# The experts' third down chunk on all 128 partitions, its spare rows zeroed once, instead of on 96

## The chip, the cores and the metric

The kernel runs on one core of a Trainium2 chip. The metric is the device time of one execution in microseconds (us), and of several executions their median.

## What is computed

The input x has 4 x 512 = 2048 tokens (rows) of width D = 512. Two layers follow one another, each with a residual:

```python
x = x + _L0_xattn_ref(_layernorm(x), itok, ctx, ctx, ctx)     # a token's expert is one of 4, by its id
x = x + _L0_ffn_ref(_layernorm(x), router, w_up_gate, w_down, shared_w_up_gate, shared_w_down)

# inside _L0_ffn_ref, with E, K, I, J = (8, 2, 352, 1408)
gate_up = jnp.einsum('ecd,edm->ecm', buf, w_up_gate)          # buf: E x C x 512, C = 640 slots an expert
gate, up = jnp.split(gate_up, [I], axis=-1)
h = jax.nn.silu(gate) * up
out_buf = jnp.einsum('eci,eid->ecd', h, w_down)
```

The routed part sends each token to its two best of eight experts, weights the two results by a softmax and adds them. The shared part is the same gated product with inner width J = 1408 for all tokens. The inner width of a routed expert, I = 352, is what the change is about: it is two chunks of 128 and one of 96.

## The kernel before

**Numbers.** All large products run in float32r. Each operand is split into a high and a low part (HI, LO), and a product is three matmul passes: LO x HI, HI x LO, HI x HI (`PASSES`). ScalarE (ACT) copies the high part (`copy_hi`, L572), VectorE (DVE) subtracts it to get the low part (`copy_lo`, L743), and the sums gather in PSUM.

**Stages.** First the small experts of the first layer, a tile of 128 tokens at a time (`pe_step`, L1252). Then the shared expert: 11 inner chunks j times 4 blocks b of 512 tokens, each with a gate and an up product (L1316) and a down product (`down_block`, L1347) whose result DVE adds to the block's four token tiles in `acc` (`add_down`, L958). Then the 8 routed experts. For an expert e, TensorE runs six units u, made of a half h of its 640 slots (256, then 384) and a chunk c: `up_unit` (L1429) makes gate and up, 12 matmuls each. `down_unit` (L1442) makes the down product of one tile t of 128 slots: three passes over three chunks, nine matmuls of 512 columns, the third chunk with `0:CH[2]` = 96 rows of weights and activations. In the last expert `early_down` and `late_down` run the first two chunks of a tile apart from the third.

**Memory.** `dn_w` (split down weights, two expert buffers) and `a3_t` (split gated activations of the experts) lie in `area_b`, where the transposed input of the shared expert, `h2_t`, lay before: one quarter of the area for each block b. So the experts' operands can be written as soon as the shared expert's last up product has read the block. `a3_t`'s third chunk lies in block 2's quarter.

**Order.** Every engine runs its own list, written out by hand, and waits on semaphores that count. `s_u` counts finished up products of the shared expert; the last four of them, for blocks 0 to 3, are `NBLK - NB + 1` to `NBLK`. `s_add` counts DVE's adds. GpSimd (POOL) issues most DMAs. Around the change its list is: `load_g(0)`, `store_block(0)`, `store_block(1)`, `load_g(1)`, `store_block(2)`, `store_block(3)`, then a wait for the landing of all 16 stores (`s_out`), then the experts. `store_block(b)` (L526) writes the four tiles of block b to the output with an indirect DMA each, after DVE's last add to that tile. `load_g(e)` (L505) fetches an expert's five input tiles with ordinary DMAs. The first thing of each expert on POOL is `gather_out(e)` (L512), which fetches output rows for `weighted` (L1157) to add to. TensorE runs `down_block(NJ - 1, NB - 1)`, its last of the shared expert, and goes straight on into `pe_expert(0, True, False)`.

Of the kernel before, what the change touches and what calls it, by code (L numbers as in the profile page):

```python
# [25 lines left out]
F32 = mybir.dt.float32  # L26
# [3 lines left out]
P = 128  # L30
HI, LO = 0, 1
# [5 lines left out]
def after(eng, sem, count):  # L37

    if not isinstance(count, int) or count > 0:
        eng.wait_ge(sem, count)  # L40
# [18 lines left out]
def routed_block_program(nc, x, ids, ctx_w, router, w_ug, w_dn, sh_ug, sh_dn, out):  # L59
# [13 lines left out]
    CH = [P, P, I - 2 * P]  # L73
    NC = len(CH)
    NB = 4
# [4 lines left out]
    NBLK = NJ * NB  # L80
# [17 lines left out]
    with ExitStack() as ctx:  # L98
# [3 lines left out]
        def sem(name):  # L102
            return ctx.enter_context(nc.semaphore(name))
# [19 lines left out]
        dn_w = area_b[:, 0:6144].rearrange("p (b c h n) -> p b c h n", b=2, c=NC, h=2)  # L123
        a3_t = area_b[:, 6144:9984].rearrange("p (c h n) -> p c h n", c=NC, h=2)
# [55 lines left out]
        def acc_tile(u):  # L180
            return acc[:, home(u // BT)][:, u % BT]
# [68 lines left out]
        ps = ctx.enter_context(nc.psum_tensor("ps", [P, 8, 512], F32))  # L250
# [32 lines left out]
        s_g, s_u, s_sl, s_mul = sem("gate_ready"), sem("up_ready"), sem("silu2_ready"), sem("gated2_ready")  # L283
# [16 lines left out]
        s_g3, s_u3, s_sl3, s_mul3 = sem("gate3_ready"), sem("up3_ready"), sem("silu3_ready"), sem("gated3_ready")  # L300
        s_ah3, s_al3, s_d3, s_y3 = sem("a3_hi"), sem("a3_lo"), sem("down3_ready"), sem("rows3_ready")
        s_put = sem("rows3_stored")

        block = ctx.enter_context(nc.Block(no_gpsimd_drain=True))

# [102 lines left out]
        def _(pool):  # L408
# [90 lines left out]
            def load_g(e, tiles):  # L499

                for t in tiles:
                    if e == 0:
                        pool.wait_ge(s_gst[t], 64 * E)
                    after(pool, s_t3, (e - 1) * CT + t + 1)
                    pool.dma_start(g_in[:, t, 0:D], g_rows[e * CT + t]).then_inc(s_gin[t], 16)  # L505

            def gather_out(e):

                after(pool, s_put, 16 * CT * e)
                for t in range(CT):  # L510
                    w = e * CT + t
                    pool.indirect_dma_start(out_new[:, t], None, of,  # L512
                                            bass.IndirectOffsetOnAxis(ap=get2[:, w:w + 1], axis=0),
                                            bounds_check=T - 1, oob_is_err=False).then_inc(s_oin[t], 16)

            def store_out(e, t):
                w = e * CT + t
                pool.wait_ge(s_y3, w + 1)
                pool.indirect_dma_start(of, bass.IndirectOffsetOnAxis(ap=put2[:, w:w + 1], axis=0),  # L519
                                        out_new[:, t], None, bounds_check=T - 1, oob_is_err=False).then_inc(s_put, 16)  # L520

            def store_block(b):

                for t in range(b * BT, (b + 1) * BT):
                    pool.wait_ge(s_add, NBLK * BT - NT + t + 1)
                    pool.indirect_dma_start(of, bass.IndirectOffsetOnAxis(ap=tok_i[:, t:t + 1], axis=0),  # L526
                                            acc_tile(t), None, bounds_check=T - 1, oob_is_err=False).then_inc(s_out, 16)

            def pool_expert(e):
                if e > 0:  # L530
                    for t in range(HALF[1][0], CT):
                        store_out(e - 1, t)
                gather_out(e)
                if e + 2 < E:
                    load_g(e + 2, (0, 1, 2))
                for t in range(CT):
                    pool.wait_ge(s_oin[t], 16 * (e + 1))
                for t in range(*HALF[0]):
                    store_out(e, t)
                if e + 2 < E:  # L540
                    load_g(e + 2, (3, 4))
# [12 lines left out]
                pick_rows(w)  # L554
            load_g(0, range(CT))
            store_block(0)
            store_block(1)
            load_g(1, range(CT))
            store_block(2)
            store_block(3)  # L560
            pool.wait_ge(s_out, 16 * NT)
            for e in range(E):
                pool_expert(e)
# [644 lines left out]
        def _(pe):  # L1208
# [23 lines left out]
            for j in range(NT):  # L1232
                mm = pe.matmul(ps[:, 5, 0:2 * (GT + 1)], pick1[:, j, :], vals1[:, j].rearrange("p w c -> p (w c)"),
                               start=(j == 0), stop=(j == NT - 1))
# [151 lines left out]
            for j in range(ROUTING):  # L1386
                for b in range(NB):
# [14 lines left out]
                    if n == 12:  # L1402
# [4 lines left out]
                                  start=True, stop=True).then_inc(s_cnt2, 1)  # L1407
# [10 lines left out]
            def up_unit(e, u):  # L1418
                h, c = u // NC, u % NC
                v, m, t0, t1 = e * 6 + u, CH[c], HALF[h][0], HALF[h][1]  # L1420
                n = (t1 - t0) * P
                after(pe, s_tl3, e * CT + t1)
                for g, read, signal in ((0, s_sl3, s_g3), (1, s_mul3, s_u3)):
                    after(pe, s_ul, (NJ + e * NC + c) * 2 + g + 1)
                    after(pe, read, v)
                    i = 0
                    for w, a in PASSES:
                        for k in range(KD):
                            mm = pe.matmul(ps[0:m, g, 0:n], up_w[:, c, g, w, k, 0:m],  # L1429
                                           g_t[:, e % 2, a, k, t0 * P:t1 * P],  # L1430
                                           start=(i == 0), stop=(i == 3 * KD - 1))
                            i += 1
                    mm.then_inc(signal, 1)

            def down_part(e, t, chunks):

                h = 0 if t < HALF[0][1] else 1
                after(pe, s_al3, e * 6 + h * NC + chunks[-1] + 1)
                after(pe, s_dl, NJ + (e + 1) * NC)
                for a, w in PASSES:  # L1440
                    for c in chunks:
                        mm = pe.matmul(ps[:, 2 + t % 4, :], a3_t[0:CH[c], c, a, t * P:(t + 1) * P],  # L1442
                                       dn_w[0:CH[c], e % 2, c, w, :], start=(a == LO and c == 0),
                                       stop=(a == HI and w == HI and c == NC - 1))
                return mm

            def down_unit(e, t):
                after(pe, s_y3, e * CT + (t == 4))
                down_part(e, t, range(NC)).then_inc(s_d3, 1)
# [6 lines left out]
            def pe_expert(e, first, last):  # L1456
                for u in range(6):
                    up_unit(e, u)
                    if u == 0 and not first:
                        down_unit(e - 1, 2)  # L1460
                        down_unit(e - 1, 3)
                    if u == 1 and not first:
                        down_unit(e - 1, 4)
                    if 3 <= u < 5:
                        down_unit(e, u - 3)

            pe_expert(0, True, False)
            with pe.Fori(1, E - 1) as e:
                pe_expert(e, False, False)
# [2 lines left out]
            def early_down(t):  # L1472
                after(pe, s_y3, (E - 1) * CT + t - 3)
                down_part(E - 1, t, range(NC - 1))

            def late_down(t):
                down_part(E - 1, t, range(NC - 1, NC)).then_inc(s_d3, 1)
# [28 lines left out]
```

## Time and profile before

| | us |
|---|---|
| median of 3 runs (783.35 to 784.95) | 784.53 |
| the profiled execution | 783.39 |
| its span, first to last instruction | 781.3 |
| TensorE matmuls busy | 764.7 |
| DVE, POOL, ACT busy | 512.8, 253.7, 228.0 |
| sent by DMA | 107.19 MB, mean 137 GB/s |

The times are of whole executions; the profile is of one of them. PE is TensorE's matmuls, PEld its weight loads, which run beside them. Matmuls overlap, so a duration is longer than the distance from one start to the next, and a group's time is best divided by its count.

### The profile page before, as it was taken

What the parts mean: (1) busy time and instruction counts of PE and PEld (TensorE: products, weight loads), DVE (VectorE), ACT (ScalarE), POOL (GpSimd) and SP (SyncE); (2) the same over time, 40 slices, a digit from 0 to 9 for tenths busy, and PEclk for the clock granted to TensorE, in tenths of its full rate; (3) what the DMA queues carried; (4) which work ended last, traced back from release to release, by engine and by line L of the source; (5) the groups of instructions that cost most, each with busy time, mean ns of one, the idle gap of its engine ahead of it and who ended that gap; (6) DMA issues with size and microseconds to landing.
All of it is one profiled execution on the core that took longest, in us unless ns stands there. A gap on an engine that the chain in (4) does not pass through costs nothing.

```text
span 781.3 us, 12764 instructions
## 1 busy us (share of the span) xinstructions
PE 764.7 (98%) x3884; PEld 653.1 (84%) x3885; DVE 512.8 (66%) x940; ACT 228.0 (29%) x422; POOL 253.7 (32%) x325
## 2 busy tenths in 40 slices
PE   6899999989999999999999999999999999999997
PEld 6688888767788888888888888889999999999996
DVE  7788899875365876754554545786766666757632
ACT  4222333322121321112212122334343433433411
POOL 2555543200062000144433000175354343453432
PEclk9999999999999999999999999999999999999999
DMA  8432662771101101099998100257665755756422
GB/s 281 125 118 98 176 155 83 201 191 34 40 4 46 41 0 42 19 239 264 244 275 217 52 16 25 84 211 247 200 187 166 220 162 166 219 151 214 129 69 79
DMA packets 99120, 107.19 MB, mean 137 GB/s; under 512 B 20398, under 2 KB 76718, under 8 KB 99088
## 3 DMA queue, kind: packets, MB, share of 16 engines
q0 software_dynamic: 18896, 57.72, 23.8%
q1 hardware_dynamic: 80192, 49.07, 22.4%
q8 instruction: 16, 0.26, 0.1%
q14 instruction: 16, 0.13, 0.1%
HBM read 75.16 MB, written 35.28 MB: 141 GB/s over the span
## 4 chain that ended last, share of the span: by engine, by line
PE 92%; DVE 3%; DMA 2%; POOL 1%; issue 1%; ACT 0%; SPq 0%; DVEq 0%; POOLq 0%; ACTq 0%
PE ps L1316 29%; PE ps L1429 22%; PE ps L1347 15%; PE ps L1252 11%; PE ps L1442 10%; PE ps L1242 2%; PE ps L1225 1%; PE ps L1358 1%; DVE area_b L743 1%; DMA rows<-xh_rows 1%; DMA acc<-in_ctx 1%; DVE ps L869 1%; PE ps L1374 0%; POOL acc L445 0%; DMA xh_rows<-rows,put 0%
## 5 line engine op out<-in xcount | busy, mean ns | idle before, releaser
L1316 PE MATMUL ps<-area_b,area_a 128*128 128x512 f32 x1032 | 242.1, 390 | 2.6 <-ACT area_b L572 2.3
L1316 PEld LDWEIGHTS ps<-area_b,area_a 128*128 128x128 f32 x1032 | 193.1, 188 | 44.2 <-ACT area_b L572 2.7
L1429 PE MATMUL ps<-area_a 128*128 (+5 forms) x1152 | 173.6, 308 | 0.0
L1429 PEld LDWEIGHTS ps<-area_a 128*128 128x128 f32 (+1 forms) x1152 | 168.2, 180 | 5.6
L1347 PE MATMUL ps<-area_a 128*128 128x512 f32 x528 | 127.0, 389 | 0.0
L1347 PEld LDWEIGHTS ps<-area_a 128*128 128x128 f32 x528 | 99.0, 188 | 21.0 <-DVE area_a L743 0.4
L1252 PE MATMUL ps<-area_a,area_b 128*128 x456 | 114.7, 400 | 1.8 <-ACT area_b L572 1.0
L958 DVE TENSOR_TENSOR acc<-acc,ps 128x512 f32<-128x512 f32 x176 | 115.0, 683 | 0.0
L988 DVE TENSOR_TENSOR gated<-gated,ps 128x512 f32<-128x512 f32 x44 | 30.2, 687 | 119.9 <-PE ps L1316 119.8
L1252 PEld LDWEIGHTS ps<-area_a,area_b 128*128 128x128 f32 x456 | 82.8, 188 | 19.3 <-issue 2.7
L1442 PE MATMUL ps<-area_b 128*128 (+2 forms) x360 | 88.8, 395 | 0.0
L495 POOL DMA_INDIRECT rows<-xh_rows,pos x40 | 41.0, 1024 | 134.8 <-DVE ve L1099 85.8
L519 POOL DMA_INDIRECT out_x<-acc,put x40 | 42.0, 1051 | 119.1 <-DVE acc L1157 83.4
L1442 PEld LDWEIGHTS ps<-area_b 128*128 128x128 f32 (+1 forms) x360 | 66.9, 189 | 13.0
L648 ACT ACTIVATE gated<-ps 128x512 f32<-128x512 f32 x44 | 26.3, 598 | 139.0 <-PE ps L1316 139.0
L1147 DVE TENSOR_TENSOR gated<-gated,ps 128x256 f32<-128x256 f32 (+3 forms) x48 | 23.1, 482 | 51.1 <-PE ps L1429 51.1
L743 DVE TENSOR_TENSOR area_a<-raw_u,area_a 128x512 fp32r<-128x512 f32 (+1 forms) x68 | 43.0, 661 | 20.4 <-ACT area_a L572 19.6
L572 ACT ACTIVATE area_a<-gated 128x512 fp32r<-128x512 f32 x44 | 27.8, 633 | 97.4 <-DVE gated L988 96.4
L512 POOL DMA_INDIRECT acc<-out_x,get x40 | 42.4, 1060 | 27.1 <-DMA out_x<-acc,put 14.7
L572 ACT ACTIVATE area_b<-gated 128x256 fp32r<-128x256 f32 (+3 forms) x48 | 22.6, 471 | 93.6 <-DVE gated L1147 91.9
L572 ACT ACTIVATE area_b<-ps 128x512 fp32r<-128x512 f32 x54 | 31.4, 597 | 63.4 <-PE ps L1242 50.9
L526 POOL DMA_INDIRECT out_x<-acc,tok_i x16 | 17.0, 1061 | 83.2 <-DVE acc L958 80.1
(160 smaller groups left out, 689.5 us busy)
## 6 DMA issues: line engine op xcount, KB each, us to landing
g_rows<-rows SPq DMA_DIRECT2D x160, 64.0 KB, 3.3
rows<-g_rows POOLq DMA_DIRECT2D x40, 256.0 KB, 5.5
raw_u<-in_L_ffn_w_up_gate SPq DMA_DIRECT2D x32, 256.0 KB, 4.0
raw_u<-n_L_ffn_shared_w_up_gate SPq DMA_DIRECT2D x22, 256.0 KB, 3.6
acc<-in_ctx SPq DMA_DIRECT2D x4, 1024.0 KB, 9.0
acc<-xh_rows SPq DMA_DIRECT2D x4, 1024.0 KB, 5.6
raw_d<-in_L_ffn_w_down SPq DMA_DIRECT2D x16, 256.0 KB, 4.8
acc<-xh_rows SPq DMA_DIRECT2D x12, 256.0 KB, 4.7
```

Source lines behind the costliest of these rows:

```text
L495: pool.indirect_dma_start(g_in[:, t], None, half_rows, bass.IndirectOffsetOnAxis(ap=pos2[:, w:w + 1], axis=0), bounds_check=2 * T - 1, oob ...
L512: pool.indirect_dma_start(out_new[:, t], None, of, bass.IndirectOffsetOnAxis(ap=get2[:, w:w + 1], axis=0), bounds_check=T - 1, oob_is_err= ...
L519: pool.indirect_dma_start(of, bass.IndirectOffsetOnAxis(ap=put2[:, w:w + 1], axis=0), out_new[:, t], None, bounds_check=T - 1, oob_is_err= ...
L572: act.activation(dst, src, ACT.Copy).then_inc(signal, 1)
L743: dve.tensor_tensor(dst, src, hi.bitcast(F32), ALU.subtract).then_inc(signal, 1)
L958: dve.tensor_tensor(y, y, ps[:, 2 + t, :], ALU.add).then_inc(s_add, 1)
L988: dve.tensor_tensor(gated[:, b % 2], gated[:, b % 2], ps[:, 1, :], ALU.mult).then_inc(s_mul, 1)
L1252: mm = pe.matmul(ps[:, bank, :], lhs[:, a, k, :], area_a[:, bass.ds(e * (2 * KD * D) + (b * KD + k) * D, D)], start=(n == 0), stop=(n == 3 ...
L1316: mm = pe.matmul(ps[:, g, :], weights[:, g, w, k, :], h2_t[:, b, m, k, :], start=(i == 0), stop=(i == 3 * KD - 1))
L1347: mm = pe.matmul(ps[:, 2 + t, :], a2_t[:, b % 2, a, t * P:(t + 1) * P], sh_d[:, w, :], start=(i == 0), stop=(i == 2))
L1429: mm = pe.matmul(ps[0:m, g, 0:n], up_w[:, c, g, w, k, 0:m], g_t[:, e % 2, a, k, t0 * P:t1 * P], start=(i == 0), stop=(i == 3 * KD - 1))
L1442: mm = pe.matmul(ps[:, 2 + t % 4, :], a3_t[0:CH[c], c, a, t * P:(t + 1) * P], dn_w[0:CH[c], e % 2, c, w, :], start=(a == LO and c == 0), s ...
```

## The change

Rows 96 to 127 of the third chunk are set to zero, in both buffers of `dn_w` and in `a3_t`, by three memsets on POOL. No other write of the kernel reaches these rows afterwards. The down product of the experts then takes all three chunks with 128 rows. A new semaphore, `s_zero`, counts the memsets, and TensorE waits for all three before expert 0.

```diff
+        s_zero = sem("short_chunk_zeroed")
...
+            def zero_rows(b, part):
+
+                pool.wait_ge(s_u, NBLK - NB + b + 1)
+                pool.memset(part.bitcast(F32), 0.0).then_inc(s_zero, 1)
+
...
             load_g(0, range(CT))
             store_block(0)
+            zero_rows(0, dn_w[CH[2]:P, 0, 2])
             store_block(1)
+            zero_rows(1, dn_w[CH[2]:P, 1, 2])
             load_g(1, range(CT))
             store_block(2)
             store_block(3)
+            zero_rows(2, a3_t[CH[2]:P, 2])
             pool.wait_ge(s_out, 16 * NT)
...
-                        mm = pe.matmul(ps[:, 2 + t % 4, :], a3_t[0:CH[c], c, a, t * P:(t + 1) * P],
-                                       dn_w[0:CH[c], e % 2, c, w, :], start=(a == LO and c == 0),
+                        mm = pe.matmul(ps[:, 2 + t % 4, :], a3_t[:, c, a, t * P:(t + 1) * P],
+                                       dn_w[:, e % 2, c, w, :], start=(a == LO and c == 0),
...
+            pe.wait_ge(s_zero, 3)
             pe_expert(0, True, False)
```

Two places in the order of instructions matter. On POOL, around the end of the shared expert, stood (L505 is `load_g`, L526 `store_block`, L512 `gather_out`):

```order
L505 DMA rows<-g_rows 128x512 [waits picked_rows_stored4]
L526 DMA out_x<-acc,tok_i 2048x512 [waits acc_added] x8
L505 DMA rows<-g_rows 128x512 [waits g_transposed] x5
L526 DMA out_x<-acc,tok_i 2048x512 [waits acc_added] x8
L512 DMA acc<-out_x,get 128x512 [waits output_written]
```

and in the changed kernel, where these lines are L506, L527 and L513, stands:

```order
L506 DMA rows<-g_rows 128x512 [waits picked_rows_stored4]
L527 DMA out_x<-acc,tok_i 2048x512 [waits acc_added] x4
L533 MEMSET area_b 32x1024 [waits up_ready]
L527 DMA out_x<-acc,tok_i 2048x512 [waits acc_added] x4
L533 MEMSET area_b 32x1024 [waits up_ready]
L506 DMA rows<-g_rows 128x512 [waits g_transposed] x5
L527 DMA out_x<-acc,tok_i 2048x512 [waits acc_added] x8
L533 MEMSET area_b 32x1280 [waits up_ready]
L513 DMA acc<-out_x,get 128x512 [waits output_written]
```

The first two memsets follow the stores of blocks 0 and 1, and the third follows all sixteen stores. On TensorE, the step from the shared expert's last down product (L1356, before L1347) into expert 0's first up product (L1438, before L1429) now reads:

```order
L1356 MATMUL ps<-area_a 128x512 [waits acc_added]
L1356 MATMUL ps<-area_a 128x512 x2
L1438 MATMUL ps<-area_a 128x256 [waits up_w_lo,g_lo,short_chunk_zeroed]
L1438 MATMUL ps<-area_a 128x256 x11
L1438 MATMUL ps<-area_a 128x256 [waits up_w_lo]
```

Its first up matmul has one wait more; the rest of TensorE's list keeps its order.

## Rows read from the trace of the kernel before

**Rows 1.** The page, part 1: busy time of each engine.
```profile
PE 764.7 (98%) x3884; PEld 653.1 (84%) x3885; DVE 512.8 (66%) x940; ACT 228.0 (29%) x422; POOL 253.7 (32%) x325
```
**Rows 2.** The page, part 4: the chain that ended last, by line.
```profile
PE ps L1316 29%; PE ps L1429 22%; PE ps L1347 15%; PE ps L1252 11%; PE ps L1442 10%; PE ps L1242 2%; PE ps L1225 1%; PE ps L1358 1%; DVE area_b L743 1%; DMA rows<-xh_rows 1%; DMA acc<-in_ctx 1%; DVE ps L869 1%; PE ps L1374 0%; POOL acc L445 0%; DMA xh_rows<-rows,put 0%
```
**Rows 3.** Windows of the routed experts: length, then each engine's busy time.
```profile
524.30:540.00 15.70, 15.70 (x111) 15.25 (x110) 11.22 (x22) 6.15 (x14) 10.24 (x11) 1.00 0.68 231
540.00:777.00 237.00, 237.00 (x1405) 218.59 (x1403) 147.00 (x253) 84.92 (x181) 95.44 (x104) 1.00 0.55 169
```
**Rows 4.** Groups by shape, the down product: busy us, mean ns of one.
```profile
L1442 PE MATMUL ps<-area_b 128*128 x180 | 56.5, 395 | 0.0
...
L1442 PE MATMUL ps<-area_b 96*128 x90 | 35.6, 396 | 0.0
```
**Rows 5.** The chain in order of time: start, length, what, how many.
```profile
499.88 2.72 PE ps L1316 x12
...
537.40 2.10 PE ps L1442 x9
...
770.94 4.15 PE ps L1442 x18
```
**Rows 6.** POOL's timeline: start, length, what, idle time before it.
```profile
509.55 0.97 POOL L526 DMA_INDIRECT out_x<-acc,tok_i  x1 [0.30 <-issue]
512.96 1.33 POOL L526 DMA_INDIRECT out_x<-acc,tok_i  x1 [2.43 <-DVE acc L958]
...
517.54 0.97 POOL L526 DMA_INDIRECT out_x<-acc,tok_i  x1 [0.30 <-issue]
518.50 2.76 POOL L505 DMA_DIRECT2D rows<-g_rows  x5
...
530.77 0.97 POOL L526 DMA_INDIRECT out_x<-acc,tok_i  x1 [0.30 <-issue]
534.45 1.05 POOL L512 DMA_INDIRECT acc<-out_x,get  x1 [2.71 <-DMA out_x<-acc,tok_i]
```
**Rows 7.** DVE's timeline around the end of the shared expert.
```profile
519.03 0.69 DVE L988 TENSOR_TENSOR gated<-gated,ps 128x512 f32<-128x512 f32 x1 [1.61 <-PE ps L1316]
...
523.32 2.47 DVE L958 TENSOR_TENSOR acc<-acc,ps 128x512 f32<-128x512 f32 x4
...
527.68 0.42 DVE L1147 TENSOR_TENSOR gated<-gated,ps 128x256 f32<-128x256 f32 x1 [1.25 <-PE ps L1429]
```
**Rows 8.** TensorE's timeline: the first up matmuls of expert 0.
```profile
524.54 12.86 PE L1429 MATMUL ps<-area_a 128*128 128x256 f32 x96
```
**Rows 9.** Groups by shape on POOL: its memsets of 128 rows.
```profile
L414 POOL MEMSET ident<- 128x128 f32 x1 | 0.2, 204 | 0.3 <-POOLq L1496 0.3
...
L422 POOL MEMSET restart<- 128x64 f32 x1 | 0.1, 143 | 0.0
```
**Rows 10.** ACT's timeline: an operation that waited for DVE's of 519.03.
```profile
519.75 0.63 ACT L572 ACTIVATE area_a<-gated 128x512 fp32r<-128x512 f32 x1 [2.91 <-DVE gated L988]
```
**Rows 11.** Windows at the end; behind POOL's busy time the granted clock.
```profile
777.00:781.30 4.30, 0.16 (x1) 0.00 (x0) 0.75 (x1) 0.00 (x0) 1.94 (x2) 0.80 0.29 108
...
777.20:779.50 2.30, 0.00 (x0) 0.00 (x0) 0.75 (x1) 0.00 (x0) 1.73 (x2) 1.00 0.53 201
779.50:781.30 1.80, 0.00 (x0) 0.00 (x0) 0.00 (x0) 0.00 (x0) 0.21 (x1) 0.51 0.02 0
```
**Rows 12.** Window at the start, L1225 on PE alone: length, busy, clock.
```profile
6.70:11.40 4.70, 4.70 (x22) 1.00 1.03 389
```
**Rows 13.** Groups by shape, L1225, from 6.6 to 11.4 and from 13.65 to 15.2 us.
```profile
L1225 PE MATMUL ps<-ident,acc 128*128 128x128 f32 x22 | 5.0, 423 | 2.5 <-DMA acc<-in_ctx 2.5
...
L1225 PE MATMUL ps<-ident,acc 128*128 128x128 f32 x16 | 2.0, 276 | 0.0
```
**Rows 14.** Groups by shape, 524.3 to 533 us: up matmuls of 256 columns.
```profile
L1429 PE MATMUL ps<-area_a 128*128 128x256 f32 x48 | 5.9, 283 | 0.0
```
**Rows 15.** TensorE's waits after 60 us: in total, times, longest.
```profile
PE ps L1316 <- ACT area_b L572: 2.3, 1, 2.3
```

## The prediction

> **What bounds the kernel now.** The page comes first. TensorE is busy for 764.7 of 781.3 us, 98% of the span, and no other engine is above 66% [rows 1]. The chain that ended last agrees: its first six lines are all PE, and L1442, the expert down product that the change edits, is 10% [rows 2]. So a gain must come out of TensorE's own time, and any new wait of TensorE is paid in full unless it is given back. The windows tell whether it could be: from 524.3 to 540 us TensorE is busy for 15.70 of 15.70 us, and from 540 to 777 us for 237.00 of 237.00 [rows 3]. The experts have no idle time of TensorE in which a delay could vanish.
>
> The profiled execution took 783.39 us, of which 781.3 are the span and 2.1 lie around it. The median of the three runs, 784.53, is 1.14 above it. I add the sum to both and forecast the median. A difference under 0.2% (1.6 us) I count as no change, since a measurement of this kernel can hardly tell less.
>
> **Part 1, the arithmetic: little to win.** The edit gives the third chunk of the expert down product 128 rows in place of 96. Does a 96-row matmul take less time or more? The groups by shape show 395 and 396 ns for one matmul of either height [rows 4]. Durations overlap, so the distance from start to start is what counts: in the chain, nine down matmuls (128, 128, 96 rows, three times over) take 2.10 us, or 0.233 us each [rows 5]. Shared-expert matmuls with the same 512 columns and never a change of height take 2.72 us for 12, or 0.227. Near the end, where the heights stand in long runs (12 matmuls of 128, then 6 of 96), 18 down matmuls take 4.15 us, or 0.231 [rows 5]. So a full chunk costs nothing, and the constant changes of height in the nine may cost a few ns. Bounds: nothing, if 0.233 belongs to these operands whatever their height; 360 x (0.233 - 0.227) = 2.2 us at most. The edit can't reach beyond the undisturbed pitch, so I take the middle, since the row with few changes lies between: **-1.2 us**, with ends 0 and -2.2.
>
> The Trainium skill has a rule for this place ("TensorEngine Tiling (Array Packing)", "Key Properties"): changing the tiling mode drains the engine. If a step from 128 to 96 rows were such a change, each would expose the gap between a duration and a distance, 395 - 233 = 162 ns, some 240 times, and the edit would win nearly 39 us. The nine in 2.10 us exclude it here: they contain five such steps, and at 0.227 each they leave 0.06 us over, no room for one drain.
>
> **Part 2, the new wait: where the time goes.** The first matmul of expert 0 now waits for all three memsets. The third stands on POOL behind store_block(3), so ask when POOL gets there. Its timeline [rows 6] shows a queue that lags: store_block(0) and (1) end at 510.52 and 518.51, load_g(1) runs to 521.26, and then eight indirect stores follow back to back, about 0.97 us each with 0.30 between them. The last starts at 530.77 and ends at 531.74. They aren't held by data: the last four adds of DVE run from 523.32 to 525.79 [rows 7]. It is POOL's own pace, and in the kernel before nobody cares, since TensorE passes from the shared expert into expert 0 at 524.54 [rows 8].
>
> Now the memsets, which POOL hasn't run in this size before. Its rows for small ones read 143 ns for 128x64 and 204 ns for 128x128 [rows 9]: 61 ns for 64 more elements in a row, 0.95 ns per element. From there 128x1024 would be 204 + 896 x 0.95 = 1.05 us, and 1280 columns 1.30 us. If instead the total number of elements counted, 32x1024 is twice 128x128 (0.41 us), and 32x1280 is 0.51 us. The two rows differ in length alone, so they don't decide. I take the first reading: it needs only more of the same, while the second needs 32 rows to be shared out over lanes that serve 128.
> - Memset 1 lands at 510.5, in the 2.43 us in which POOL waits for DVE ahead of 512.96 [rows 6]: nothing. Without that cover it would be 1.05 more.
> - Memset 2 stands at 518.5 in front of load_g(1), and everything behind it is back to back: +1.05.
> - Memset 3 follows the last store: +1.30.
> - Passing on a semaphore: ACT starts 0.03 us after the DVE operation that it waits for (519.03 + 0.69 = 519.72 against 519.75 [rows 7, 10]); with one for TensorE's refill I take 0.1.
>
> The wait opens at 531.74 + 1.05 + 1.30 + 0.1 = 534.19, and TensorE, which was to start at 524.54, is late by **+9.65 us**. With memsets by total size it is 531.74 + 0.41 + 0.51 + 0.1 - 524.54 = 8.2 us, the lower end.
>
> The Trainium skill ("GPSIMD Engine Reference", "Instruction dispatch") gives each core of POOL its own 16 partitions, so that 32 rows keep two cores at work and the length of a row sets the time. No row here shows that, and the sum stands on the slope of the rows.
>
> Who waits behind it? All 72 up matmuls of expert 0's first half, with ACT and DVE, which run on them; they use the pause to finish conversions. load_g(1) is 1.05 later, and DVE's turn_g(1, 0), which follows those adds, may wait for it; the stall covers that, and without the stall it would eat the 1.25 us that DVE idles ahead of 527.68 [rows 7]. POOL's gather_out(0) goes from 534.45 [rows 6] to about 536.8, but its reader moves 9.65 us, so it gains slack. Nothing on TensorE is saved later: it was never idle there [rows 3].
>
> **Part 3, the clock.** A pause of nearly 10 us leads TensorE out of its fast level. The profile shows a fall at the very end: TensorE has 0.16 us of work left at 777.00; from 777.2 to 779.5 the granted clock reads 1.00, and from there to the end 0.51, which is the 1.2 GHz level [rows 11]. So 2.3 us of idleness were enough there, and 9.65 are four times that. What coming back costs, the start shows. The clock column reads 1.00 there too, but the durations tell otherwise: the transposes of L1225 take 423 ns each in the first stretch and 22 of them fill 4.70 us, 0.214 apart; the same operation later takes 276 ns [rows 12, 13]. TensorE had been idle for 2.5 us before that stretch [rows 13] and worked without a break from 6.70 to about 11.5, 4.8 us, before it was fast. In expert 0's first half a matmul of 256 columns costs 0.120 us (48 in 5.9 [rows 14]); at the low level as wide a stream as the transposes' would cost about 0.214. In 4.8 us of it 22 get done, which the fast level does in 2.7: **+2.1 us**. Bounds: nothing, if it comes back at once, and 4.2, if the slow stretch lasts twice as long.
>
> The rule in the Trainium skill that speaks against this change is the same one ("TensorE: Matmul & The Clock Gate", "The HAM clock gate"): an idle array is throttled to 1.2 GHz and has to earn 2.4 GHz by working. By that rule the trace agrees, with 423 against 276 ns.
>
> **The sum.** +9.65 + 2.1 - 1.2 = +10.55 us: 783.39 becomes 793.9 for the profiled execution, and the median 784.53 becomes **795.0 us**, 1.3% slower.
>
> **The rivals.**
> - *The clock stays or is back at once.* For: the clock column shows no low stretch between the start and 777 us. Against: TensorE's longest idle time after 60 us is 2.3 us [rows 15], so it was never tried. It gives 795.0 - 2.1 = 792.9. Chance 0.08.
> - *The wait costs more*: memsets of twice the price (+2.35), as might be if rows that start at partition 96 are served in more than one go. For: POOL has no memset of part of the rows to compare. Against: the small ones scale with the row. 795.0 + 2.35 = 797.4. Chance 0.07.
> - *The wait is met in time, and the even pitch wins.* Place: the wait in front of expert 0. If POOL had finished its stores before TensorE arrives, no stall and no fall of the clock would be left, and the time would be 784.53 - 1.2 = 783.3, at best 782.3. It decides at one point: the third memset would have to end by 524.4, so the last store by 523.1, 8.6 us earlier than the trace has it. In the trace the adds that it waits for end at 525.79, after that point, so even an instant POOL would be late. Chance 0.02.
> - *It changes nothing*, because stall and gain come out smaller than 1.6 us together. Even an instant POOL behind the last add would need about 2.7 us (525.79 + 1.30 + 0.1 - 524.54), so only a clock that stays and the full gain of 2.2 lead there. Chance 0.02.
>
> **How the numbers follow.** My forecast has 0.81. Its ends are 784.53 + 8.2 + 0 - 2.2 = 790.5 and 784.53 + 9.65 + 4.2 = 798.4, but all costs at one end is unlikely. From 792.0 to 798.0 the range holds most of it, the rival with a steady clock and the one with dear memsets; a tenth on either side is left out. Slower by over 0.2%: 0.96; within: 0.02; faster: 0.02.
>
> **What the changed profile would show.** (a) TensorE's waits: one new one, of some 9.5 us, at the first up matmul of expert 0, released by POOL. (b) POOL's timeline: a memset of about 1.05 us before 512.96, one between store_block(1) and load_g(1), one of about 1.30 after the last store. (c) A granted clock near 0.5 from some 2 us into the pause to about 4.8 us after its end; up matmuls there at over 400 ns. (d) Nine down matmuls in less than 2.10 us, near 2.07; 2.10 would say that height is nothing. (e) From the first up matmul of expert 0 to the end of the span 257.7 us: the 256.8 of before (781.3 - 524.54), 2.1 more for the clock and 1.2 less for (d). The prediction is wrong if TensorE doesn't wait at the joint, if the pause is under 8 us, or if a second wait appears among the experts.

## The result, and the profile after

The changed kernel takes 794.67 us (median of 5 executions, 792.52 to 795.23) against 784.53 before: ratio 1.0126, 95% interval 1.0115 to 1.0138. It is 1.3% slower, where 795.0 was forecast (range 792.0 to 798.0). Its profiled execution took 793.46 us with a span of 791.7, so 10.4 us more of span than before.

[rows 15] show the one long wait of TensorE in the kernel before. In the changed kernel there are two (who waited for whom, us in total, times, longest):

```profile
PE ps L1438 <- POOL area_b L533: 9.0, 1, 9.0
...
PE ps L1325 <- ACT area_b L581: 2.3, 1, 2.3
```

The new one is on POOL's memset, at the first up matmul of expert 0. The other is the old one. POOL's timeline in the changed kernel, to be read beside [rows 6]:

```profile
509.99 0.97 POOL L527 DMA_INDIRECT out_x<-acc,tok_i  x1 [0.30 <-issue]
511.00 0.95 POOL L533 MEMSET area_b<- 32x1024 f32 x1
513.40 1.34 POOL L527 DMA_INDIRECT out_x<-acc,tok_i  x1 [1.45 <-DVE acc L967]
...
518.93 1.00 POOL L533 MEMSET area_b<- 32x1024 f32 x1
519.83 2.77 POOL L506 DMA_DIRECT2D rows<-g_rows  x5
522.90 1.02 POOL L527 DMA_INDIRECT out_x<-acc,tok_i  x1 [0.30 <-DVE acc L967]
...
531.93 0.97 POOL L527 DMA_INDIRECT out_x<-acc,tok_i  x1 [0.31 <-issue]
532.88 1.21 POOL L533 MEMSET area_b<- 32x1280 f32 x1
535.63 1.07 POOL L513 DMA_INDIRECT acc<-out_x,get  x1 [1.54 <-DMA out_x<-acc,tok_i]
```

The first memset (511.00) lies in the gap in which POOL waits for DVE: the idle time ahead of 513.40 is 1.45 us where it was 2.43. The second pushes everything behind it. The third follows the last of sixteen stores. The chain that ended last passes through them and into TensorE:

```profile
531.93 0.97 POOL out_x L527
532.90 1.20 POOL area_b L533
534.10 0.04 issue
534.14 14.70 PE ps L1438 x96
548.84 2.08 PE ps L1451 x9
```

L1438 and L1451 are L1429 and L1442 of the kernel before. The 96 up matmuls, 12.86 us long in [rows 8], take 14.70; nine down matmuls take 2.08 where [rows 5] have 2.10. Four windows tell why the first are slow (length, then busy time of PE, PEld, DVE, ACT, POOL, then the granted clock, the DMA share and GB/s):

```profile
525.20:527.80 2.60, 0.00 (x0) 0.00 (x0) 1.67 (x3) 0.00 (x0) 1.98 (x3) 1.00 0.79 315
527.90:534.10 6.20, 0.00 (x0) 0.00 (x0) 0.00 (x0) 0.00 (x0) 5.08 (x5) 0.50 0.55 213
534.20:538.10 3.90, 3.90 (x18) 3.90 (x19) 0.00 (x0) 0.38 (x1) 2.07 (x2) 0.50 0.17 37
538.20:545.00 6.80, 6.80 (x58) 6.80 (x58) 4.90 (x10) 2.46 (x6) 4.19 (x5) 1.00 0.72 195
```

With no work the granted clock stays at 2.4 GHz until 527.8, is at 1.2 GHz for the rest of the pause and for the next 4 us of work, and then returns. In the slow 3.90 us 18 matmuls are under way, in the fast 6.80 us 58. The groups by shape from 534 to 538 us have the length of one of the slow ones, 422 ns where [rows 14] have 283:

```profile
L1438 PE MATMUL ps<-area_a 128*128 128x256 f32 x18 | 4.2, 422 | 9.0 <-POOL area_b L533 9.0
```

### The profile page after: what moved, and what is told of

Its sections match the earlier page's. It is cut to its first block, busy times and chain, and to the rows that moved or that the text cites. A ratio compares the mean times of both kernels' runs of the same rounds, so it can differ in the third digit from the quotient of the medians.

```text
span 791.7 us, 12767 instructions
## 1 busy us (share of the span) xinstructions
PE 766.0 (97%) x3884; PEld 654.8 (83%) x3885; DVE 512.9 (65%) x940; ACT 227.9 (29%) x422; POOL 256.5 (32%) x328
## 4 chain that ended last, share of the span: by engine, by line
PE 90%; DVE 3%; POOL 2%; DMA 2%; issue 2%; ACT 0%; SPq 0%; POOLq 0%; DVEq 0%; ACTq 0%
PE ps L1325 28%; PE ps L1438 22%; PE ps L1356 14%; PE ps L1261 11%; PE ps L1451 10%; PE ps L1251 2%; PE ps L1234 1%; PE ps L1367 1%; DVE area_b L752 1%; DMA rows<-xh_rows 1%; POOL out_x L527 1%; DMA acc<-in_ctx 1%; DVE ps L878 1%; PE ps L1383 0%; POOL acc L446 0%
## 5 line engine op out<-in xcount | busy, mean ns | idle before, releaser
L1438 PE MATMUL ps<-area_a 128*128 (+5 forms) x1152 | 175.5, 311 | 9.0 <-POOL area_b L533 9.0
L1438 PEld LDWEIGHTS ps<-area_a 128*128 128x128 f32 (+1 forms) x1152 | 169.8, 182 | 14.9 <-POOL area_b L533 9.4
L1356 PE MATMUL ps<-area_a 128*128 128x512 f32 x528 | 127.0, 389 | 0.0
L1356 PEld LDWEIGHTS ps<-area_a 128*128 128x128 f32 x528 | 99.0, 188 | 21.0 <-DVE area_a L752 0.4
L1451 PE MATMUL ps<-area_b 128*128 (+1 forms) x360 | 87.7, 392 | 0.0
L1451 PEld LDWEIGHTS ps<-area_b 128*128 128x128 f32 x360 | 66.4, 188 | 12.5
L513 POOL DMA_INDIRECT acc<-out_x,get x40 | 42.4, 1061 | 26.0 <-DMA out_x<-acc,put 14.7
L581 ACT ACTIVATE area_a<-raw_u 128x512 fp32r (+3 forms) x68 | 38.4, 599 | 17.9 <-PE ps L1325 17.1
```

What stands on the lines that cost most here:

```text
L513: pool.indirect_dma_start(out_new[:, t], None, of, bass.IndirectOffsetOnAxis(ap=get2[:, w:w + 1], axis=0), bounds_check=T - 1, oob_is_err= ...
L581: act.activation(dst, src, ACT.Copy).then_inc(signal, 1)
L1356: mm = pe.matmul(ps[:, 2 + t, :], a2_t[:, b % 2, a, t * P:(t + 1) * P], sh_d[:, w, :], start=(i == 0), stop=(i == 2))
L1438: mm = pe.matmul(ps[0:m, g, 0:n], up_w[:, c, g, w, k, 0:m], g_t[:, e % 2, a, k, t0 * P:t1 * P], start=(i == 0), stop=(i == 3 * KD - 1))
L1451: mm = pe.matmul(ps[:, 2 + t % 4, :], a3_t[:, c, a, t * P:(t + 1) * P], dn_w[:, e % 2, c, w, :], start=(a == LO and c == 0), stop=(a == HI ...
```

## The experiments

Ratios are against the kernel before on the same chip. Where a profile's span is compared, a short fall of the clock near 174.6 us, which some executions have and others not, is to be kept apart; it comes with the filling of the other wait, further down in this section.

**The third memset ahead of load_g(1).** Only its place in POOL's list changes.

```diff
             store_block(1)
             zero_rows(1, dn_w[CH[2]:P, 1, 2])
+            zero_rows(2, a3_t[CH[2]:P, 2])
             load_g(1, range(CT))
             store_block(2)
             store_block(3)
-            zero_rows(2, a3_t[CH[2]:P, 2])
```

> The change, but the third memset (a3_t's rows) stands ahead of load_g(1) instead of behind the last store. Theory (place in POOL's queue is the cost): it ends near 521.2, before TensorE arrives at 524.5, so there is no wait and no low clock, and only the evener pitch is left: 784.53 - 1.15 = 783.4 us, TensorE's waits as in the kernel before. Rival (the wait or the memsets themselves cost): some us above 784.5, with a wait of TensorE at the first up matmul of expert 0.

Measured: 782.89 us (12 executions), ratio 0.9981, interval 0.9972 to 0.9991. The POOL and TensorE timelines of this kernel:

```profile
519.64 2.09 POOL L533 MEMSET area_b<- 32x1024 f32 x2
521.65 2.76 POOL L506 DMA_DIRECT2D rows<-g_rows  x5
```
```profile
519.90 5.96 PE L1356 MATMUL ps<-area_a 128*128 128x512 f32 x24
525.70 12.86 PE L1438 MATMUL ps<-area_a 128*128 128x256 f32 x96
538.40 2.24 PE L1451 MATMUL ps<-area_b 128*128 128x512 f32 x9
```

The last two memsets end at 521.73, TensorE comes at 525.70 and doesn't wait, the up matmuls are back at 12.86 us. POOL's stores behind the memsets and the fetches of output rows come 3 to 4.5 us later than in [rows 6] (gather_out(0) at 538.97). Of this 1.16 us is the lateness of the whole execution, whose TensorE reaches expert 0 at 525.70 and not at 524.54. TensorE waits for none of it. The same work in another place turns 1.3% slower into 0.2% faster: the place in POOL's list was the cost.

**The third memset between the stores of blocks 2 and 3.**

```diff
             store_block(2)
+            zero_rows(2, a3_t[CH[2]:P, 2])
             store_block(3)
-            zero_rows(2, a3_t[CH[2]:P, 2])
```

> The change, but the third memset stands between store_block(2) and store_block(3). Theory (POOL's backlog, 1.28 us a store): four stores fewer ahead of it, so TensorE starts expert 0 at about 529.0 instead of 534.1, 5.1 us earlier: 794.67 - 5.1 = 789.6 us. The pause is then near 4 us; if the granted clock falls 2.7 us into it as in the changed kernel, coming back still costs 1.8 us; if it doesn't fall, 787.7. Rival (the pause is bound by something else than the stores, such as the landing of the output rows): 794.7, no change.

Measured: 788.62 us, ratio 1.0059 (1.0040 to 1.0079). TensorE's timeline:

```profile
529.32 14.38 PE L1438 MATMUL ps<-area_a 128*128 128x256 f32 x96 [3.88 <-POOL area_b L533]
```

Four stores fewer ahead of the memset bring TensorE's start from 534.14 to 529.32, 4.82 us earlier where 5.1 were expected; the stores, not the landing of rows, fill the pause. The median is 1.0 below the 789.6 expected. The up matmuls take 14.38 us, so this pause of 3.88 us costs nearly as much clock (14.38 - 12.86 = 1.52 us) as the one of 9.03. In this execution the granted clock fell at 529.2, only just ahead of TensorE's start, and came back at 532.6, 3.3 us into the work.

**Memsets and wait, with 96 rows.**

```diff
-                        mm = pe.matmul(ps[:, 2 + t % 4, :], a3_t[:, c, a, t * P:(t + 1) * P],
-                                       dn_w[:, e % 2, c, w, :], start=(a == LO and c == 0),
+                        mm = pe.matmul(ps[:, 2 + t % 4, :], a3_t[0:CH[c], c, a, t * P:(t + 1) * P],
+                                       dn_w[0:CH[c], e % 2, c, w, :], start=(a == LO and c == 0),
```

> The change's memsets and its wait with the down product on 96 rows as before. Theory (two separate terms): the wait in full, and the nine down matmuls back at 2.10 us: 794.67 + 1.15 = 795.8 us, busy time of the down product 88.8 us against 87.7. Rival (the 1.1 us came from somewhere else, such as another phase of the loops): 794.7, down product at 87.7.

Measured: 795.37 us, ratio 1.0134 (1.0113 to 1.0156). The interval holds the changed kernel's 1.0126 as well, so the time alone doesn't tell. The profile's groups do:

```profile
L1451 PE MATMUL ps<-area_b 128*128 (+2 forms) x360 | 88.8, 395 | 0.0
```

The down product is back at 88.8 us; in the changed kernel it is 87.7. The wait is there as well:

```profile
534.74 14.94 PE L1438 MATMUL ps<-area_a 128*128 128x256 f32 x96 [9.04 <-POOL area_b L533]
```

The two terms are separate. After the same pause the up matmuls take 14.94 us here and not 14.70: the clock costs 2.08 us in this execution, against 1.84 in the changed kernel's.

**Even rows alone.** The kernel before, with the third down chunk on 128 rows, no memset and no wait.

```diff
-                        mm = pe.matmul(ps[:, 2 + t % 4, :], a3_t[0:CH[c], c, a, t * P:(t + 1) * P],
-                                       dn_w[0:CH[c], e % 2, c, w, :], start=(a == LO and c == 0),
+                        mm = pe.matmul(ps[:, 2 + t % 4, :], a3_t[:, c, a, t * P:(t + 1) * P],
+                                       dn_w[:, e % 2, c, w, :], start=(a == LO and c == 0),
```

> The kernel before with the third down chunk on 128 rows and nothing else: no memset, no wait. Rows 96 to 127 hold what the shared expert left there, so the result is not the reference's; the work of TensorE is that of the changed kernel. Theory (even height evens the pitch): nine down matmuls in about 2.08 us instead of 2.10, down product busy 87.7 us instead of 88.8, 784.53 - 1.15 = 783.4 us. Rival (zeros in those rows make it, by their data): pitch stays at 0.233, 784.5.

Measured: 782.99 us (11 executions), ratio 0.9982 (0.9973 to 0.9991). Groups, then the chain:

```profile
L1442 PE MATMUL ps<-area_b 128*128 (+1 forms) x360 | 87.7, 392 | 0.0
```
```profile
537.61 2.08 PE ps L1442 x9
...
553.03 4.11 PE ps L1442 x18
```

Stale data in the 32 rows gives the same 87.7 us as zeros, so it is the height and not the data. It is also the gain of the early memset, to 0.1 us: there the memsets cost nothing that these runs can tell.

**Chunk outside, pass inside, 96 rows.**

```diff
-                for a, w in PASSES:
-                    for c in chunks:
+                for c in chunks:
+                    for a, w in PASSES:
```

> The kernel before (96 rows) with the down product's loops exchanged: chunk outside, pass inside, so the height changes twice in nine matmuls and not six times. Theory (each change of height disturbs the matmuls behind it): part of the gain, the pitch between 0.230 and 0.232, 784.53 - 0.6 = 783.9 us. Rival (matmuls of 96 rows are themselves slower): pitch stays at 0.233 on average, 784.5, with the longer steps behind the 96-row ones.

Measured: 783.93 us, ratio 0.9995 (0.9986 to 1.0004), which doesn't tell it from no change. The profile:

```profile
L1442 PE MATMUL ps<-area_b 128*128 (+3 forms) x360 | 88.3, 394 | 0.0
```
```profile
539.71 2.09 PE ps L1442 x9
...
555.16 4.14 PE ps L1442 x18
```

There are as many 96-row matmuls as before, and about half of the gain is there (88.8, 88.3, 87.7). So the rival, that 96-row matmuls are slow in themselves, falls; what costs is the change from one height to the other. The start times tell it step by step. This table is worked out from the traces: the mean distance in ns from the start of the n-th down matmul of a series to that of the next down matmul. "All 128" is the run with even rows alone. Steps 1 to 8 are means of 31 series, steps 9 to 11 of the eight series that are longer than nine.

```
n                          1    2    3    4    5    6    7    8    9    10   11
128 and 96 mixed (before)  231  234  234  233  230  233  235  232  233  233  232
all 128                    231  234  232  228  231  232  228  230  227  227  227
by chunk, 96               231  234  233  228  231  232  233  234  228  230  227
```

After it comes over from the up product, the even series is uneven for some eight steps and then settles at 227 ns. With a change of height at two of every three steps it doesn't settle; by chunk it follows the even one up to the sixth step, which is the change to 96 rows, and is thrown off again. The kernel before has a long run of each height too, in its last expert. There twelve 128-row matmuls are down at 226 to 227. The distances from each of the six 96-row matmuls behind them to the next are 233, 236, 228, 232, 231 and 227, and from the next six, of 128 rows again, 232, 236, 229, 232, 231 and 227. The short ones come down to 227 like the full ones. What in the engine does this no run here shows.

**The same order with even rows.** The early memset and the loops exchanged.

> The change with the third memset ahead of load_g(1), 128 rows everywhere, and the down product's loops exchanged as in the run by chunk. Theory (height is what disturbs): the order makes no difference once all heights are equal, pitch 0.2297 and time as the run with the early memset, 783.4 us. Rival (what disturbs is a change of chunk or pass): pitch lower than 0.2297 towards 0.227, up to 1 us less, 782.4.

Measured: 783.37 us, ratio 0.9977 (0.9960 to 0.9993); the down product is at 87.7 us again. Once heights are equal the order of the loops makes no difference.

**Idle matmuls in the pause, first attempt.**

```diff
+            for n in range(80):
+                pe.matmul(ps[:, 0, 0:P], ones[:, :], ones[:, :], start=True, stop=True)
             pe.wait_ge(s_zero, 3)
```

> The changed kernel with 80 idle matmuls (ones by ones, 128 columns, result unused) ahead of the wait, at 0.109 us each some 8.7 us, just less than the pause. Theory (of the 10.1 us, 1.8 are the clock): the granted clock stays at the high level through the pause, TensorE still starts expert 0 near 534.1, and its first 96 up matmuls take 12.86 us instead of 14.70: 794.67 - 1.84 = 792.8 us. Rival (the slow first matmuls come from their operands or from refilling, not from the clock): 794.7.

Measured: 801.17 us, ratio 1.0213 (1.0193 to 1.0233), 8.4 and 6.5 us above what the theory and its rival expected. TensorE's timeline shows why: 80 calls of a float32 matmul are 160 instructions, so that the filling was twice as long as meant and outlasted the pause.

```profile
525.89 18.03 PE L1477 MATMUL ps<-ones 128*128 128x128 f32 x160
```

From 525.8 to 543.6 the granted clock reads 1.00, so it stays up with work in the pause. The time says nothing on the theory.

**Idle matmuls in the pause, 38 of them.**

> The changed kernel with idle matmuls ahead of the wait, 38 calls and not 80, since the trace of the run before showed two instructions for each float32 call (160 of them, 18.0 us). 76 by 0.112 us are 8.5 us, inside the pause of 9.0. Theory (1.8 of the 10.1 us are the clock): high level throughout, expert 0 starts near 534, its first 96 up matmuls take 12.86 us and not 14.70: 794.67 - 1.84 = 792.8 us. Rival (they are slow for another reason): 794.7.

Measured: 793.22 us, ratio 1.0109 (1.0095 to 1.0124). TensorE's timeline, then a window of the pause, whose last figures are again the granted clock, the DMA share and GB/s:

```profile
525.07 8.65 PE L1477 MATMUL ps<-ones 128*128 128x128 f32 x76
534.24 12.96 PE L1438 MATMUL ps<-area_a 128*128 128x256 f32 x96 [0.52 <-POOL area_b L533]
```
```profile
524.50:534.00 9.50, 9.22 (x80) 8.91 (x78) 2.47 (x5) 0.00 (x0) 7.67 (x8) 1.00 0.65 251
```

TensorE still can't start expert 0 before 534.24, but the up matmuls take 12.96 us and not 14.70: 1.74 us come back, and the median falls by 1.45. The intervals of the two ratios overlap (1.0095 to 1.0124, and 1.0115 to 1.0138), so it is the trace and not the time that decides. The slow start of expert 0 is the clock, since operands, memsets and the end of the wait are as in the changed kernel.

**Filling the other wait.** In the profile with the early memset the clock also falls near the start of the shared expert:

```profile
165.00:174.60 9.60, 7.67 (x33) 5.78 (x32) 6.19 (x10) 3.48 (x6) 0.00 (x0) 1.00 0.67 147
174.60:178.00 3.40, 3.40 (x9) 2.63 (x8) 2.60 (x5) 0.16 (x1) 0.00 (x0) 0.50 0.82 229
```

It comes 1.5 us after the end of the wait for ACT that [rows 15] show with 2.3 us, and the 24 up matmuls there take 7.55 us, where the kernel before has 5.99 in its profile:

```profile
173.14 7.55 PE L1325 MATMUL ps<-area_b,area_a 128*128 128x512 f32 x24 [1.93 <-ACT area_b L581]
```

The edit puts eight matmuls of 512 columns, whose result nobody reads, into that wait (`keep_warm`, a helper that the kernel has already). It is made to the kernel with the early memset:

```diff
+                    if n == 3:
+                        pe.wait_ge(s_sl, n)
+                        keep_warm(0, 8)
                     if 0 < n < NB:
                         pe.wait_ge(s_tth, (n + 1) * BT)
```

> The change with the third memset ahead of load_g(1), and 8 idle matmuls of 512 columns in front of the shared expert's block n = 3, where TensorE waits 1.9 to 2.3 us for ACT. In many executions of every kernel the granted clock falls for 3.4 us just behind that wait (in the profile of the early memset from 174.6 us), which there made 24 up matmuls take 7.55 us against 5.99. Theory (that wait lets the clock fall): granted clock 1.00 in every execution, and the median comes down to the undisturbed ones, 782.89 - 0.9 = 782.0 us. Rival (the dip has nothing to do with the wait): 782.9, still with dips; or the idle matmuls come late and cost up to 0.5 us: 783.4.

Measured: 782.41 us, ratio 0.9967 (0.9951 to 0.9983), with a mean granted clock of 0.999 or 1.000 in all seven executions.

```profile
171.74 2.07 PE L1273 MATMUL ps<-area_a 128*128 128x512 f32 x8
174.21 5.99 PE L1325 MATMUL ps<-area_b,area_a 128*128 128x512 f32 x24 [0.40 <-ACT area_b L581]
```

This is the lowest median of the kernels run. It is 0.4 above what was expected of it, and its interval overlaps that of the early memset alone, so that the filling itself gains something is likely by the clock but not shown by the time.

**The filling without the rest.** The kernel before with the same three lines.

> The kernel before with the same 8 idle matmuls and nothing else. Theory: granted clock above 0.998 in every execution, median 784.4 - 0.9 = 783.5 us, so the gain of filling the wait adds to that of even rows. Rival: 784.4, no change.

Measured: 783.78 us, ratio 0.9992 (0.9982 to 1.0002), against 784.63 for the kernel before on the same chip. The interval just holds no change. The granted clock is 0.998 to 1.000, where 12 of 19 executions of the kernel before on that chip had 0.997.

## Why the prediction was right, point by point

The queue on POOL, the fall of the clock and the evener pitch are all shown by the runs. Two sizes were off: the wait's own delay was half a us too large, and the clock 0.3 us. The sum fits better than they do.

| term | forecast | measured | from |
|---|---|---|---|
| start of expert 0 | +9.65 | +9.60 | 524.54 [rows 8], 534.14 |
| of this, by the wait | +9.65 | +9.16 | less 0.44 by which the execution was late |
| clock | +2.1 | +1.84 | 12.86 [rows 8], 14.70 |
| pitch of the down product | -1.2 | -1.1 | 88.8, 87.7 |
| sum | +10.55 | +10.34 | span: +10.4 |

- **The wait.** The mechanism is shown: the third memset stands behind sixteen stores at 1.28 us each, and moving it alone takes the wait away. That +9.65 was hit so closely is luck in part. This execution reached POOL's first store 0.44 us later (505.75 against 505.31), and TensorE was late by as much at the shared expert's last down products (519.20 against 518.76); it was so already at 160 us, so the change has no part in it. Without the wait TensorE would have started expert 0 at 524.98, and the wait put it off by 534.14 - 524.98 = 9.16 us. The forecast is 0.5 higher because the second memset delayed what stands behind it by 0.90 us and not 1.05, the third took 1.21 and not 1.30, TensorE followed 0.05 after it and not 0.1, and the last eight stores went through 0.18 us faster than in the kernel before, where one of them took 1.15 us. The pause as the profile has it is 9.03 us.
- **The memsets' price.** The reading by the length of a row was right: 32x1024 took 0.95 and 1.00 us and 32x1280 took 1.21, which is (1.21 - 0.204) / 1152 = 0.87 ns for each column beyond the 128 of [rows 9], where 0.95 was forecast. The lower bound by the total number of elements is out, and so is the rival of memsets at twice the price. By the Trainium skill ("GPSIMD Engine Reference", "Instruction dispatch") each core works on its own 16 partitions. The trace agrees: 32 rows cost about as much for each column (0.87 ns) as 128 rows do (0.95).
- **The clock.** It fell 2.8 us into the pause, where some 2 were forecast, and came back 4.0 us into the work. The start of the kernel had 4.8 us of slow work, hence a forecast of 2.1 where this execution lost 1.84. The size isn't the same each time: the run with memsets, wait and 96 rows lost 2.08 us after the same pause, and the one with the memset between the stores 1.52. (In the working, 48 matmuls in 5.9 us are 0.123 us each and not 0.120; the 2.7 us go with 0.123.) The idle matmuls show that it is the clock, and the rival in which the clock stays is out. The Trainium skill ("TensorE: Matmul & The Clock Gate", "The HAM clock gate") has 1.2 GHz as the state of an idle array and 2.4 GHz as that of a busy one. The trace agrees, with 0.50 in the pause and 1.00 from 538.2 on. That rival's ground against itself, a longest idle time of 2.3 us in which the clock was never tried, held for the one profile at hand: in six other profiles the clock fell behind that very wait, as the last section tells.
- **The pitch.** -1.2 was the middle between 0 and -2.2, a choice more than a derivation, and -1.1 came. The reason given, the constant change of height, is shown by the run by chunk and that with stale rows. The Trainium skill ("TensorEngine Tiling (Array Packing)", "Key Properties") has a change of tiling mode drain the engine. A change between 128 and 96 rows brings no such drain here: the gain of all removed changes together is 1.1 us, where by the prediction's own estimate a drain at each would have given nearly 39.
- **After the joint.** No second wait, and 257.6 us from the first up matmul of expert 0 to the end of the span, where 257.7 were forecast. As the prediction said, TensorE has no idle time there in which a delay could vanish.
- **The rival of the other side**, faster by 1.2 if the wait is met in time, didn't come by the change as it stands. It came with the memset moved: 782.89 and, with stale rows, 782.99. Its condition was rightly stated for the order of the change, and its price is what these two runs measured: 1.4 us on each chip's own base.

The median of after stands 1.2 above its profiled execution, much as before (1.14). The last section says where some of that may come from: the profiled execution had a mean granted clock of 0.993, and the three of five with the longer times had 0.991.

## What to carry to other kernels

A one-time preparation belongs where its engine has time and its operands are just free, not where it stands nicely in the code: ask what is queued ahead of it, and when its reader arrives. An in-order queue with a backlog turns 3 us of memsets into a 9 us wait. Here a pause of TensorE of 4 or 9 us cost its length and then 1.5 to 2.1 us of slow clock, and idle matmuls into a free PSUM bank gave 1.74 us of that back.

## What the hardware showed unexpectedly

Full and short chunks cost the same per matmul once a run of one height has settled (227 ns), but changing between them as this kernel did costs some 3 ns a matmul: 232.8 against 229.7 ns on average of all steps, 1.1 us in all. The height of the array that is used was not the thing to save; its evenness was.

The clock of TensorE fell in some executions and not in others, after the same short wait in front of 174 us. Of the ten profiles without a filling there, six show the fall, with waits of 1.9 to 2.8 us, and four don't, with waits of 2.2 to 2.5 us. So the length of the wait doesn't decide it, and what does stays open. With the early memset the three executions with a mean granted clock of 1.000 took 781.94, 782.21 and 782.52 us, and the nine with 0.998 had a median of 783.18. That is a good part of the spread of these executions, and it is why a term of 1 us had to be read from the trace or from a dozen executions.
